# An eigensolver and two graph layers on eight cores: the Householder loop with its matrix turned over and Q on TensorE, a two-round eigenvalue search, a split wy product

## The chip, the cores and the metric

The kernel runs on 8 cores of one Trainium2 chip. The batch of 128 graphs is split: each core takes 16 graphs of 120 nodes and 512 features, and computes the eigenvectors, which all graphs share, for itself. The metric is the device time of the slowest core in microseconds.

## The reference

The parts that the change touches are these. `A` is one 120 x 120 adjacency matrix; `x` holds 128 graphs.

```python
h = relu(layernorm(x))
Ln = dinv[:, None] * (diag(degv) - A) * dinv[None, :]
_, U = eigh(Ln)                                   # 120 eigenvectors
agg = einsum('vn,bvd->bnd', U, h)
out = relu(agg @ W1 + b1) @ W2 + b2
g_x = maxpool2(conv(out, g_w, g_b)); theta_x = conv(out, th_w, th_b); phi_x = maxpool2(conv(out, ph_w, ph_b))
y = softmax(theta_x @ phi_x) @ g_x
z = batch_norm(conv(y, wo_w, wo_b)) + out
x = x + einsum('nv,bvd->bnd', U, z) + z
# second layer, on h = relu(layernorm(x)):
A_l = relu(zn @ zn.T), zn = normalized h @ W_lang.T;  A_g = exp(-dist(h @ W_grav.T) / 2)
x = x + (w * causal(A_l) + (1 - w) * causal(A_g)) @ (h @ W_V.T) @ W_O.T
```

## The kernel before

A core's program has four stretches, one behind the other.

**Householder loop.** `Ln` is made tridiagonal in STEPS = 118 steps, each a `for j in range(STEPS)` in the blocks of TensorE, VectorE, ScalarE and GpSimd. The engines meet by semaphores (the dictionary `hh`), one count per step. Every partition holds the same pivot row (`row_even` and `row_odd` in turn), so that scalars of the step are there on all partitions as 120 x 1 columns. A step runs so. VectorE sums the squares of the row (line 474, `junk`) and ScalarE takes the root (line 364, `norm`). From it VectorE makes `nbeta` (line 493), and from this the vector `vcol` (498), the pair `off`, `ab` and its reciprocal (504). GpSimd adds `nbeta` to the head of the row (line 207, `v0`). TensorE multiplies the matrix by the row (line 259, into `hh_y`, started before `nbeta` is there) and by `vcol` (line 263, `hh_p`). VectorE sums `y` times the row (508, `junk_y`), ScalarE scales `y` (372, `ys`) and the row (373, `vn_row`), and VectorE writes the next row (525) and `u_row` (528). TensorE then updates the matrix in PSUM by a rank two product (lines 271, 275, 276), and ScalarE copies it back to SBUF (378, `mat`), for the next line 259. The matrix Q that gathers the reflections (`qt`) is updated aside: product by `vcol` on TensorE (268), scaled on ScalarE (382, `q_add`), subtracted on GpSimd (195). A float32 product is two passes, `x2` in the rows. Idle products (line 63, `hh_warm`) are put in by hand, five per step.

**Eigenvalue search.** For each of 120 eigenvalues the signs of pivots at a set of shifts are counted, and the interval is narrowed: one round with GRID = 16 shifts and ROUNDS = 2 with 2 x SHIFTS = 24. A round is 59 rows, each of two reciprocals (line 655) and two fused operations (line 658) of half the width, in two groups that overlap. After a round TensorE counts signs (305) and pairs the halves (309), which VectorE reads (681). Beside the rounds the other engines do side work that the layers need later (`beside_round`, table `SIDE_OF`): layer norm, transpose and W1 product of the 16 graphs, and 5 preparations of weights. TensorE's instructions of a round's side work stand ahead of that round's counting. Then VectorE picks the vectors' parts (720, 723) and solves them in SOLVES = 5 times (778 to 781).

**Layers.** From 481 us the two layers run over quads of graphs, pipelined in software, most of it on TensorE. In the first layer line 1514 multiplies the softmax's output (`prob_t`, two tiles of 512 columns) by `gt` in full float32, per graph two products of two passes (`x4` in a row of the chain). Line 1526 is a product in three passes, from operands that are split into a high and a low part. ScalarE brings one tile of `prob_t` and `gt` from PSUM (lines 1653, 1643), VectorE the other tile (1775).

## Time and profile before

| | |
|---|---|
| median of 3 runs (slowest core) | 821.16 us (820.91 to 821.27) |
| profiled execution: span of the slowest core, on which all rows below are | 830.6 us (its only own time) |
| spans of the 8 cores in it | 812.6 to 830.6 us |
| Householder loop, line 474 of the first step to that of the last | 8.7 to 328.8 us |
| search and solves | to 473.7 us |
| layers | from 481 us |
| TensorE busy | 748.3 us, 90% |
| VectorE busy | 649.5 us, 78% |
| ScalarE busy | 337.4 us, 41% |
| GpSimd busy | 201.7 us, 24% |

Busy time is of the whole span; idle products count as busy.

### The profile page before, as it was taken

Reading aid. Unit: us, or ns where it says so; the run is one execution under the profiler, and the core shown is the slowest. Engines: PE = TensorE matmul, PEld = TensorE weight load, DVE = VectorE, ACT = ScalarE, POOL = GpSimd, SP = SyncE. Lnnn points to the kernel's source line nnn. Section 1 sums busy time; section 2 is a strip of 40 time slices with the busy share of each in tenths; the row PEclk is TensorE's granted clock in tenths of the full one; section 3 lists DMA queues with packets and bytes.
Section 4 is the critical chain, followed back from the end, with each engine's and each line's share of the span. In section 5 each row is a group of like instructions: output and inputs, shape, how many; then the busy total and the mean of one; then the engine's idle time right before and its main releaser. Section 6 shows DMA issues by size and latency. Waiting matters only on the chain. (4 is left out here: it accounts for less than half of the span.)

```text
span 830.6 us, 15524 instructions; the slowest of 8 cores (812.6 to 830.6 us)
## 1 busy us (share of the span) xinstructions
PE 748.3 (90%) x3960; PEld 528.6 (64%) x3960; DVE 649.5 (78%) x4407; ACT 337.4 (41%) x1070; POOL 201.7 (24%) x709
## 2 busy tenths in 40 slices
PE   8899999999999999657686888999999999999897
PEld 5666666676777777444534654567766766776485
DVE  7999999999999999999998855643675367546515
ACT  3444444444444444464616023433343324433321
POOL 3555555554444444230201000000000000000000
PEclk9999999999999999878687678888999999999999
DMA  8500000000000000012100030000003000300101
GB/s 172 123 1 2 2 2 2 2 2 2 2 2 2 2 2 2 12 40 66 38 1 0 1 96 0 1 1 0 1 1 95 0 2 4 92 1 0 48 1 48
DMA packets 11219, 18.06 MB, mean 22 GB/s; under 512 B 2441, under 2 KB 3075, under 8 KB 11131
## 3 DMA queue, kind: packets, MB, share of 16 engines
q1 hardware_dynamic: 11131, 17.07, 8.1%
q8 instruction: 32, 0.52, 0.3%
q14 instruction: 56, 0.46, 0.2%
HBM read 13.14 MB, written 3.93 MB: 21 GB/s over the span
## 5 line engine op out<-in xcount | busy, mean ns | idle before, releaser
L63 PE MATMUL hh_warm<-idle 128*128 128x256 bf16 x682 | 122.0, 287 | 0.0
L63 PEld LDWEIGHTS hh_warm<-idle 128*128 128x128 bf16 x682 | 60.6, 103 | 19.2 <-issue 0.4
L372 ACT ACTIVATE y_scaled<-hh_y,off_and_ab_inv 120x119 f32<-120x119 f32 (+58 forms) x118 | 36.7, 311 | 74.1 <-DVE junk_y L508 74.1
L1434 POOL TENSOR_TENSOR rs<-ve,half_power 120x1 f32<-120x1 f32 x16 | 8.8, 548 | 231.8 <-DVE ve L1791 231.8
L658 DVE SCALAR_TENSOR_TENSOR pivot_table<-q_inv,fold_noff,pivot_table 120x12 f32<-120x12 f32 (+1 forms) x354 | 64.5, 224 | 0.0
L275 PE MATMUL hh_matrix<-u_row,vn_row 1*120 1x120 f32 x236 | 55.4, 314 | 8.3 <-DVE u_row L528 5.2
L364 ACT ACTIVATE hh_c_norm<-hh_c_s,half_power 120x1 f32<-120x1 f32 x118 | 34.8, 295 | 61.7 <-DVE junk L474 61.7
L655 DVE RECIPROCAL q_inv<-pivot_table 120x12 f32<-120x12 f32 (+1 forms) x354 | 59.6, 209 | 0.1
L275 PEld LDWEIGHTS hh_matrix<-u_row,vn_row 1*120 1x120 f32 x236 | 33.5, 179 | 39.0 <-DVE u_row L528 39.0
L195 POOL TENSOR_TENSOR qt<-qt,q_add 120x120 f32<-120x120 f32 x118 | 53.3, 452 | 12.2 <-ACT q_add L382 5.8
L259 PE MATMUL hh_y<-mat_a,hh_c_xcol 120*120 120x120 f32 x236 | 55.6, 318 | 0.4 <-POOL hh_c_xcol L203 0.4
L259 PEld LDWEIGHTS hh_y<-mat_a,hh_c_xcol 120*120 120x120 f32 x236 | 34.1, 183 | 18.9 <-ACT mat_a L378 11.2
L271 PE MATMUL hh_matrix<-mat_a,ident 120*120 120x120 f32 x236 | 44.7, 271 | 0.0
L276 PE MATMUL hh_matrix<-vn_row,u_row 1*120 1x120 f32 x236 | 43.9, 265 | 0.0
L382 ACT ACTIVATE q_add<-hh_r,hh_c_vcn 120x120 f32<-120x120 f32 x118 | 41.8, 355 | 0.0
L378 ACT ACTIVATE mat_a<-hh_matrix 120x118 f32<-120x118 f32 (+58 forms) x118 | 25.9, 220 | 39.1 <-PE hh_matrix L276 39.1
L1120 PE MATMUL lap_s<-w,front_ht 128*120 128x128 f32 x128 | 24.5, 352 | 18.6 <-ACT y_all L1074 18.2
L1648 ACT ACTIVATE prob<-bank,nmax 128x256 f32<-128x256 f32 x64 | 29.5, 471 | 24.3 <-DVE nmax L1763 24.1
L1686 ACT ACTIVATE z_t<-bank 128x480 f32<-128x480 f32 x32 | 18.0, 575 | 50.5 <-PE bank L1554 25.0
L1120 PEld LDWEIGHTS lap_s<-w,front_ht 128*120 128x120 f32 x128 | 21.1, 246 | 22.6 <-issue 22.0
L1514 PE MATMUL bank<-prob_t,gt 128*120 128x512 f32 x64 | 33.0, 641 | 2.3 <-issue 1.5
L271 PEld LDWEIGHTS hh_matrix<-mat_a,ident 120*120 120x120 f32 x236 | 34.6, 187 | 0.0
(495 smaller groups left out, 2097.2 us busy)
## 6 DMA issues: line engine op xcount, KB each, us to landing
front_x<-in_x SPq DMA_DIRECT2D x1, 3840.0 KB, 24.0
x<-in_x SPq DMA_DIRECT2D x16, 240.0 KB, 5.4
out<-x SPq DMA_DIRECT2D x16, 240.0 KB, 2.6
raw<-in_L_gnn_W_lang SPq DMA_DIRECT2D x1, 1024.0 KB, 6.6
raw<-in_L_gnn_W_grav SPq DMA_DIRECT2D x1, 1024.0 KB, 5.5
raw<-in_L_gnn_W_O SPq DMA_DIRECT2D x1, 1024.0 KB, 7.2
raw<-in_L_gnn_W_V SPq DMA_DIRECT2D x1, 1024.0 KB, 10.2
w<-in_L_gnn_W SPq DMA_DIRECT2D x2, 256.0 KB, 24.3
```

The costliest lines, as they stand in the source:

```text
L63: nc.tensor.matmul(bank[:, 0:WARM_COLUMNS], idle[:, 0:P], idle[:, 0:WARM_COLUMNS], start=True, stop=True)
L195: G.tensor_tensor(qt[:, :], qt[:, :], q_add[:, :], ALU.subtract).then_inc(hh["qt"], 1)
L259: nc.tensor.matmul(ps_y[0:N, 0:N], c["xcol"][:, 0:1].to_broadcast([N, N]), mat[:, 0:N], start=True, stop=True).then_inc(hh["y"], 1)
L271: nc.tensor.matmul(ps_m[0:N, 0:N], ident[0:N, 0:N], mat[:, 0:N], start=True, stop=False)
L275: nc.tensor.matmul(ps_m[0:N, 0:N], vn_row[:, :], u_row[:, 0:N], start=False, stop=False)
L276: nc.tensor.matmul(ps_m[0:N, 0:N], u_row[:, :], vn_row[:, 0:N], start=False, stop=True).then_inc(hh["upd"], 1)
L364: A(c["norm"][:, :], c["s2"][:, :], ACT.Sqrt, bias=keep.half_power[0:N, 4:5]).then_inc(hh["norm"], 1)
L372: A(ys[:, rest], ps_y[0:N, rest], ACT.Copy, scale=pair_inv[:, 0:1]).then_inc(hh["ys"], 1)
L382: A(q_add[:, :], ps_r[0:N, 0:N], ACT.Copy, scale=c["vcn"][:, 0:1]).then_inc(hh["qm"], 1)
L655: V.reciprocal(qinv[g][:, 0:per], table[:, i - 1, part[g]]).then_inc(s_inv[g], 1)
L658: V.scalar_tensor_tensor(table[:, i, part[g]], qinv[g][:, 0:per], fold_e2[:, i - 1:i], table[:, i, part[g]], ALU.mult, ALU.add).then_inc(s ...
L1120: last = nc.tensor.matmul(front.yb[0:N, 0:HID], htf[g % 2][:, c, :], w1[:, c, :], start=(c == 0), stop=(c == DC - 1))
```

## The change

It has three parts.

*The loop.* The matrix is turned over: the row that step `j` takes is the last live one, so the live part is always rows and columns 0 to `live(j) - 1`. Products are as wide as the live part, and the stationary tile as well, down to 66 columns (`tile_rows`). The update is three products, row by `less_p` (a scaled copy of `p`), `less_p` by row, and row by `w_row`; only the last depends on the step's last scalar, `w`. The root is taken by GpSimd (`pow`) and not by ScalarE. Q is updated in PSUM: `old_q` brings it in by a product with the identity, `turn_q` adds the rank one term, and ScalarE copies it back (`take_q`). The product `y` is made twice, one copy for VectorE and one for ScalarE. The head of `p` gets a product of one column (`p_head`). VectorE has 19 operations in a step where it had 22. The idle products are 2 per step up to step 61, then 4; a few more stand ahead of the loop.

*The search.* It has rounds of 32 and 32 shifts where it had 16, 24 and 24, and 7 solves where it had 5. Side work is cut finer: graphs 0 to 6 with 17 steps of weight preparation stand ahead of the first round's counting, graphs 7 to 13 with 12 steps ahead of the second's, graphs 14 and 15 behind.

*The layers.* The product of line 1514 is split as that of line 1526 is, for all but the first quad (12 of 16 graphs): ScalarE writes the high parts (both tiles of `prob_t`, and `gt`), and VectorE gets the low parts by subtraction (both tiles, and `gt`).

```diff
-GRID = 16
-SHIFTS = 12
-ROUNDS = 2
-SOLVES = 5
+GRID = 32
+SHIFTS = 16
+ROUNDS = 1
+SOLVES = 7
...
+WEIGHT_STEPS = [(0, s) for s in range(8)] + [(1, s) for s in range(8)] + [(2, s) for s in range(4)] \
+    + [(3, s) for s in range(8)] + [(4, 0)]
+AT_BEGIN = 3
+GRAPHS_OF = [range(0, 7), range(7, 14), range(14, B)]
+def steps_beside(g):
+    return WEIGHT_STEPS[AT_BEGIN + 2 * g:AT_BEGIN + 2 * g + 2]
...
+WARM_STEP = [(0, 2, 0, 0), (0, 3, 1, 0)]
+NARROW_FROM = 62
...
+FULL_TILE = 66
+WARM_SOLVES, WARM_SIGNS, WARM_TAIL, WARM_END, WARM_LAST = 50, 12, 18, 6, 3
...
+def live(j):
+    return N - 1 - j
+def tile_rows(rows):
+    return max(rows, FULL_TILE)
...
+                G.tensor_tensor(c["norm"][:, :], c["s2"][:, :], keep.half_power[0:N, 1:2], ALU.pow).then_inc(hh["norm"], 1)
...
+            def turn_matrix(j):
...
+                nc.tensor.matmul(ps_m[0:rows, 0:left], x[:, 0:rows], less_p[:, 0:left], start=False, stop=False)
+                nc.tensor.matmul(ps_m[0:rows, 0:left], less_p[:, 0:rows], x[:, 0:left], start=False, stop=False)
...
+                nc.tensor.matmul(ps_m[0:rows, 0:left], x[:, 0:rows], w_row[:, 0:left], start=False, stop=True)\
+                    .then_inc(hh["upd"], 1)
+            def old_q(j):
...
+                nc.tensor.matmul(ps_q[0:rows, 0:N], ident[0:N, 0:rows], qt[:, :], start=True, stop=False)
+            def turn_q(j):
...
+                nc.tensor.matmul(ps_q[0:rows, 0:N], rowx[j % 2][:, 0:rows], r_row[:, :], start=False, stop=True)\
+                    .then_inc(hh["q_new"], 1)
...
+                before_u, before_q, before_p, after_r = WARM_STEP[j >= NARROW_FROM]
...
+                    old_q(j - 1)
+                    warm(before_u)
+                    turn_matrix(j - 1)
+                    warm(before_q)
+                    turn_q(j - 1)
...
+                xcol, rest = c["xsum"][:, 0:1].to_broadcast([N, N]), slice(0, live(j))
+                nc.tensor.matmul(ps_y[0:N, rest], xcol, mat[:, rest], start=True, stop=True).then_inc(hh["y"], 1)
+                nc.tensor.matmul(ps_y2[0:N, rest], xcol, mat[:, rest], start=True, stop=True).then_inc(hh["y_again"], 1)
+                warm(before_p)
...
+                nc.tensor.matmul(ps_h[0:FULL_TILE, 0:1], vcol, mat[:, live(j) - 1:live(j)], start=True, stop=True)\
+                    .then_inc(hh["p_head"], 1)
+                nc.tensor.matmul(ps_p[0:FULL_TILE, rest], vcol, mat[:, rest], start=True, stop=True).then_inc(hh["p"], 1)
...
+                nc.tensor.matmul(ps_m[0:rows, 0:left], ident[0:N, 0:rows], mat[:, 0:left], start=True, stop=False)
...
-                nc.tensor.matmul(ps_m[0:N, 0:N], ident[0:N, 0:N], mat[:, 0:N], start=True, stop=False)
-                warm(2)
...
-                nc.tensor.matmul(ps_m[0:N, 0:N], vn_row[:, :], u_row[:, 0:N], start=False, stop=False)
-                nc.tensor.matmul(ps_m[0:N, 0:N], u_row[:, :], vn_row[:, 0:N], start=False, stop=True).then_inc(hh["upd"], 1)
-                warm(3)
+                nc.tensor.matmul(ps_r[0:FULL_TILE, 0:N], vcol, qt[:, :], start=True, stop=True).then_inc(hh["r"], 1)
+                warm(after_r)
...
+                for g in GRAPHS_OF[section]:
...
+                            prep.pe[weight](pe, step)
...
+                    if g + 1 < B:
+                        front.pe_begin(pe, g + 1)
+                    beside = steps_beside(g)
+                    for weight, step in beside[:1]:
+                        prep.pe[weight](pe, step)
+                    front.pe_graph(pe, g)
+                    for weight, step in beside[1:]:
+                        prep.pe[weight](pe, step)
...
+            def row_for_q(j):
...
+                A(r_row[0:1, :], ps_r[0:1, 0:N], ACT.Copy, scale=pair_invs[j % 2][0:1, 1:2]).then_inc(hh["r_row"], 1)
+            def take_matrix(j):
...
+                A(mat[0:left, 0:left], ps_m[0:left, 0:left], ACT.Copy).then_inc(hh["mat"], 1)
+            def take_q(j):
...
+                A(qt[0:live(j), :], ps_q[0:live(j), 0:N], ACT.Copy).then_inc(hh["qt"], 1)
...
+                A(c["square"][:, :], rowx[j % 2][:, live(j) - 1:live(j)], ACT.Square, bias=nudge[:, 0:1]).then_inc(hh["square"], 1)
...
+                    row_for_q(j - 1)
+                    take_matrix(j - 1)
...
+                    take_q(j - 1)
...
+                A(ys[:, rest], ps_y2[0:N, rest], ACT.Copy, scale=pair_inv[:, 0:1]).then_inc(hh["ys"], 1)
...
+                A(less_p[0:1, rest], ps_p[0:1, rest], ACT.Copy, scale=pair_inv[0:1, 1:2]).then_inc(hh["less_p"], 1)
...
+                V.scalar_tensor_tensor(nbeta, c["norm"][:, :], NUDGE, c["way"][:, :], ALU.max, ALU.mult).then_inc(hh["nbeta"], 1)
...
+                    .then_inc(hh["ab"], 1)
...
+                V.scalar_tensor_tensor(vcols[j % 2][:, :], ident[0:N, head], nbeta, c["xsum"][:, :], ALU.mult, ALU.add)\
+                    .then_inc(hh["vcol"], 1)
...
-                V.scalar_tensor_tensor(u_row[:, rest], x[0:1, rest], c["nh"][0:1, 0:1], ps_p[0:1, rest],
...
+                V.tensor_scalar(w_row[0:1, rest], x[0:1, rest], c["nh"][0:1, 0:1], pair_inv[0:1, 1:2], ALU.mult, ALU.mult).then_inc(hh["w"], 1)
...
+                            if plain:
+                                last = nc.tensor.matmul(bB[0:N, :], gts[i % 2][:, mc, :], probt[:, mc, :],
+                                                        start=(mc == 0), stop=(mc == MC - 1))
+                            else:
+                                last = three(bB[0:N, :], [part[:, mc, :] for part in gt_parts[i % 2]],
+                                             [part[:, mc, :] for part in probt_parts], mc == 0, mc == MC - 1)
...
+                            for mc, bk in enumerate((bD, bE)):
...
+                                A(probt_parts[0][:, mc, :], bk[:, :], ACT.Copy).then_inc(L[f"pt_hi{mc}"], 1)
...
+                        V.tensor_tensor(gt_parts[i % 2][1][:, :, :], bB[:, 0:MC * N].rearrange("p (c n) -> p c n", c=MC),
+                                        gt_parts[i % 2][0][:, :, :], ALU.subtract).then_inc(L["gt"], 1)
...
+                                V.tensor_tensor(probt_parts[1][:, mc, :], bk[:, :], probt_parts[0][:, mc, :], ALU.subtract)\
+                                    .then_inc(L[f"ptc{mc}"], 1)
```

`three` is there before (line 1523 to 1527): three products of the parts high by high, low by high, high by low.

TensorE, one step of the Householder loop before (`hh_matrix` is the matrix in PSUM):

```order
L259 MATMUL hh_y<-mat_a,hh_c_xcol 120x120
L263 MATMUL hh_p<-mat_a,v_column_odd 120x120
L268 MATMUL hh_r<-qt,v_column_odd 120x120
L271 MATMUL hh_matrix<-mat_a,ident 120x120
L63 MATMUL hh_warm<-idle 128x256 x2
L275 MATMUL hh_matrix<-u_row,vn_row 120x120
L276 MATMUL hh_matrix<-vn_row,u_row 120x120
L63 MATMUL hh_warm<-idle 128x256 x3
```

The same of the program after, from the `y` products of step 1 on to the end of step 1's update; `lap_t` is now the second `y`, `lap_s` the head of `p`, `lap_d` the matrix Q in PSUM:

```order
L291 MATMUL hh_y<-mat_a,hh_c_xsum 120x118
L292 MATMUL lap_t<-mat_a,hh_c_xsum 120x118
L297 MATMUL lap_s<-mat_a,v_column_odd 66x1
L299 MATMUL hh_p<-mat_a,v_column_odd 66x118
L301 MATMUL hh_matrix<-mat_a,ident 117x117
L305 MATMUL hh_r<-qt,v_column_odd 66x120
L268 MATMUL lap_d<-qt,ident 118x120
L259 MATMUL hh_matrix<-less_p_row,row_odd 117x117
L260 MATMUL hh_matrix<-row_odd,less_p_row 117x117
L262 MATMUL hh_matrix<-w_row,row_odd 117x117
L82 MATMUL hh_warm<-idle 128x256 x2
L274 MATMUL lap_d<-r_row,row_odd 118x120
```

Five real products and five idle ones per step become eleven real ones (one of a single column) and two idle ones, and the products with `less_p` stand ahead of the one that needs `w_row`.

GpSimd, step 1 of the loop before:

```order
L201 TENSOR_TENSOR hh_c_alpha<-row_odd,nudges 120x1
L203 TENSOR_TENSOR hh_c_xcol<-hh_c_xsum,nudges 120x1
L207 TENSOR_TENSOR row_odd<-hh_c_alpha,hh_c_nbeta 120x1
L195 TENSOR_TENSOR qt<-qt,q_add 120x120
L212 TENSOR_TENSOR hh_c_vcn<-v_column_odd,off_and_ab_inv 120x1
```

And after, where line 217 is the root and line 220 adds to the row's head:

```order
L208 TENSOR_TENSOR scal<-scal,half_power 120x1
L217 TENSOR_TENSOR hh_c_norm<-hh_c_s,half_power 120x1
L220 TENSOR_TENSOR row_even<-row_even,off_and_ab 120x1
L217 TENSOR_TENSOR hh_c_norm<-hh_c_s,half_power 120x1
L220 TENSOR_TENSOR row_odd<-row_odd,off_and_ab 120x1
L217 TENSOR_TENSOR hh_c_norm<-hh_c_s,half_power 120x1
```

GpSimd keeps two operations of a single column per step; the root is new among them and stands ahead of the head's addition, and the 120 x 120 subtraction for Q is gone.

TensorE, end of the side work ahead of the first round's counting, before (lines 1108 and 1120 are graphs, 1201 to 1208 weights, 305 and 309 the counting):

```order
L1120 MATMUL lap_s<-w,front_ht 120x128 x4
L1108 MATMUL lap_t<-ident,front_h 128x120 x4
L1120 MATMUL lap_s<-w,front_ht 120x128 x4
L1108 MATMUL lap_d<-ident,front_h 128x120 x4
L1120 MATMUL lap_s<-w,front_ht 120x128 x4
L305 MATMUL hh_matrix<-negative_pivots,pair_bf 120x480 x2
L309 MATMUL hh_warm<-middle_pivot,pair 120x16
L314 MATMUL hh_y<-counts_low,only_here 120x16 x2
L318 MATMUL hh_y<-ones_bf,all_below 120x1 x2
L1201 MATMUL hh_p<-raw 128x128 x4
```

And after, the beginning of the side work behind the loop (1170 and 1180 graphs, 1264 to 1271 weights):

```order
L1264 MATMUL hh_p<-raw 128x128 x4
L1264 MATMUL hh_r<-raw 128x256 x4
L1271 MATMUL hh_p<-ml_hi,minus_ident_twice 128x128
L1170 MATMUL lap_t<-ident,front_h 128x120 x4
L1170 MATMUL lap_d<-ident,front_h 128x120 x4
L1264 MATMUL hh_p<-raw 128x384 x4
L1180 MATMUL lap_s<-w,front_ht 120x128 x4
L1269 MATMUL hh_r<-ml_hi,minus_ident 128x128
L1271 MATMUL hh_r<-ml_hi,minus_ident_twice 128x128
L1170 MATMUL lap_t<-ident,front_h 128x120 x4
L1264 MATMUL hh_r<-raw 128x512 x4
L1180 MATMUL lap_s<-w,front_ht 120x128 x4
```

Steps of the weights now alternate with those of graphs, and seven graphs instead of five stand ahead of the first counting.

## Rows read from the trace of the kernel before

**Rows 1.** First line of the profile's page, the slowest core.

```profile
span 830.6 us, 15524 instructions; the slowest of 8 cores (812.6 to 830.6 us)
```

**Rows 2.** The instructions of line 474, odd steps: duration min/median/max in ns, first and last start.

```profile
L474 DVE SCALAR_TENSOR_TENSOR junk<-row_odd x59: 147/202/262, 12.1 to 328.8; 120x118 f32<-120x118 f32 x1, 120x116 f32<-120x116 f32 x1, 120x114 f32<-120x114 f32 x1, 120x112 f32<-120x112 f32 x1
```

**Rows 3.** Timeline of a middle step: start and duration in us, engine, line, reason of idling.

```profile
121.06 0.22 DVE L474 SCALAR_TENSOR_TENSOR junk<-row_even 120x81 f32<-120x81 f32 x1
...
121.92 0.21 DVE L493 SCALAR_TENSOR_TENSOR hh_c_nbeta<-hh_c_s2sign,hh_c_inv,hh_c_nsign 120x1 f32<-120x1 f32 x1
...
122.19 0.47 PE L259 MATMUL hh_y<-mat_a,hh_c_xcol 120*120 120x120 f32 x2
122.22 0.19 POOL L207 TENSOR_TENSOR row_even<-hh_c_alpha,hh_c_nbeta 120x1 f32<-120x1 f32 x1 [0.49 <-DVE hh_c_nbeta L493]
...
122.73 0.24 DVE L508 SCALAR_TENSOR_TENSOR junk_y<-hh_y,row_even 120x81 f32<-120x81 f32 x1
...
123.81 0.22 DVE L474 SCALAR_TENSOR_TENSOR junk<-row_odd 120x80 f32<-120x80 f32 x1
...
123.94 0.46 PE L275 MATMUL hh_matrix<-u_row,vn_row 1*120 1x120 f32 x2
...
124.14 0.28 PEld L276 LDWEIGHTS hh_matrix<-vn_row,u_row 1*120 1x120 f32 x2
...
124.54 0.50 PE L63 MATMUL hh_warm<-idle 128*128 128x256 bf16 x3
```

**Rows 4.** Timeline, a late step with 17 columns left, to the next one.

```profile
290.53 0.16 DVE L474 SCALAR_TENSOR_TENSOR junk<-row_even 120x17 f32<-120x17 f32 x1
...
292.19 0.18 DVE L508 SCALAR_TENSOR_TENSOR junk_y<-hh_y,row_even 120x17 f32<-120x17 f32 x1
...
293.07 0.16 DVE L474 SCALAR_TENSOR_TENSOR junk<-row_odd 120x16 f32<-120x16 f32 x1
```

**Rows 5.** Timeline, the loop's first product by the row.

```profile
9.55 0.75 PE L259 MATMUL hh_y<-mat_a,hh_c_xcol 120*120 120x120 f32 x2 [0.39 <-POOL hh_c_xcol L203]
```

**Rows 6.** Timeline, GpSimd's powers behind the loop, and one beside a wide VectorE operation.

```profile
335.05 0.55 POOL L1061 TENSOR_TENSOR front_rstd<-front_eps,half_power 120x1 f32<-120x1 f32 x1
...
336.88 1.16 DVE L648 TENSOR_TENSOR pivot_table<-fold_diag,shifts 120x960 f32<-120x960 f32 x1
...
337.50 0.58 POOL L1057 TENSOR_TENSOR front_var<-front_square,half_power 120x1 f32<-120x1 f32 x1 [1.49 <-ACT front_squares L1048]
```

**Rows 7.** Timeline, first and last search rows of rounds, the count, two solves.

```profile
338.31 0.36 DVE L658 SCALAR_TENSOR_TENSOR pivot_table<-q_inv,fold_noff,pivot_table 120x8 f32<-120x8 f32 x2
...
368.09 0.36 DVE L658 SCALAR_TENSOR_TENSOR pivot_table<-q_inv,fold_noff,pivot_table 120x8 f32<-120x8 f32 x2
...
417.15 0.37 DVE L658 SCALAR_TENSOR_TENSOR pivot_table<-q_inv,fold_noff,pivot_table 120x12 f32<-120x12 f32 x2
...
448.82 0.37 DVE L658 SCALAR_TENSOR_TENSOR pivot_table<-q_inv,fold_noff,pivot_table 120x12 f32<-120x12 f32 x2
...
454.51 0.18 DVE L681 TENSOR_SCALAR total<-hh_warm 120x24 f32<-120x24 f32 x1 [1.98 <-PE hh_warm L309]
...
466.11 0.16 DVE L778 SCALAR_TENSOR_TENSOR middle_part<-inward,middle_pair 120x2 f32<-120x2 f32 x1
...
467.64 0.16 DVE L778 SCALAR_TENSOR_TENSOR middle_part<-inward,middle_pair 120x2 f32<-120x2 f32 x1
```

**Rows 8.** Window over two search rounds: stretch, length; PE, PEld, DVE, ACT, POOL busy; PEclk; DMA.

```profile
332.70:409.20 76.50, 49.65 (x224) 36.95 (x223) 75.49 (x533) 43.56 (x126) 19.47 (x72) 0.80 0.14 42
```

**Rows 9.** Windows in the loop and in the layers, same columns.

```profile
120.00:180.00 60.00, 58.21 (x376) 41.27 (x374) 58.32 (x555) 29.27 (x110) 33.03 (x112) 1.00 0.01 2
588.20:666.40 78.20, 76.25 (x362) 54.28 (x361) 47.10 (x124) 29.22 (x76) 3.21 (x5) 1.00 0.10 26
```

**Rows 10.** The chain that ended last, in the second layer: start, length, engine, line, instructions.

```profile
629.58 2.79 PE bank L1526 x12
...
635.91 1.72 PE bank L1514 x4
```

475 lines of the change are left out of this document (241 added, 234 removed).

## The prediction

> **What bounds the kernel now.** I read the page's head first [rows 1]: the slowest core takes 830.6 us, 9.4 more than the median of 821.16. I sum on this core and take the difference off the median. One line then splits the span: the first operation of the Householder step runs from 8.7 to 328.8, so 117 steps take 320.1 us, 2.74 each [rows 2]. The search ends with the solves near 474, the layers take the rest.
>
> In the loop the timeline shows what one step waits for [rows 3]. From the sum of squares at 121.06 to the next at 123.81 are 2.75. Two paths join in it. The first is all scalars: root, `nbeta` at 121.92 (0.86 from the start), `junk_y` at 122.73 (1.67), then the next row at 123.81 (1.08 more). The second is the matrix: `u_row`, then lines 275 and 276, ScalarE's copy, line 259 at 122.19. The product by the row lies ahead of `junk_y` (122.19 + 0.47 = 122.66, 0.07 early), so both paths bind almost together. TensorE is no bound by count: five products at 0.20 (276 starts 0.20 behind 275) and five idle ones at 0.11 or so (`x3` takes 0.50, of which I take 0.17 as the last one's way out) are 1.55 of 2.75. Its busy time in a window, 58.21 of 60.00 [rows 9], says less, since the modelled ends cover waits. A late step goes from 290.53 to 293.07, 2.54, with `junk_y` at 1.66 [rows 4]. So the part up to `junk_y`, the head, does not shrink with the columns (1.67, 1.66), and the part behind it, the tail, does (1.08, 0.88).
>
> In the search VectorE is the bound, busy 75.49 of 76.50 where TensorE is busy 49.65 [rows 8]. In the layers it is TensorE, 76.25 of 78.20 [rows 9].
>
> **The loop, per step.** *Root on GpSimd.* Before, with ScalarE's root, `nbeta` stands at 0.86. No row before has a root on GpSimd inside the loop; the nearest is `pow` on one column, 0.55 [rows 6]. Squares 0.22, 0.09 to be seen, 0.55, and 0.05 to `nbeta`: 0.91, say 0.90. Bounds: at 0.19, what GpSimd's addition takes [rows 3], 0.54 and the other scalars would bind at about 0.7; held up as the 0.58 against 0.19 of [rows 3, 6] but by a shorter operation (R2), 1.05. *Behind `nbeta`.* Its duration is 0.15 instead of 0.21 since it has no column of scalars to fetch but constants (the nearest rows with constants, line 490 at 124.54, show 0.15), 0.09 to reach GpSimd, the head's addition 0.19, 0.05 to VectorE: `junk_y` at 0.90 + 0.48 = 1.38, against 1.67. It was later before since VectorE ran four operations in between (498 to 504) and since `y` itself came at 1.60; I take it that both now fit in the 0.48. *Tail.* `junk_y`, the scaling of `y`, the next row: same operations, 1.08. That gives 2.46 against 2.75, 0.29 less. Late the squares take 0.16 for 0.22: `nbeta` at 0.85, `junk_y` 1.33, tail 0.88, so 2.21 against 2.54, 0.33 less.
>
> *Does the matrix keep up?* Behind the last scalar now stands one product instead of two: 0.20 less on that path. It bound with 0.07 to spare, so 2.75 - 0.07 - 0.20 = 2.48, level with the scalars' 2.46. I therefore take 0.27 for the mean step and not 0.31; the bounds are 0.20 (only the product is gained) and 0.33.
>
> *Does TensorE keep up?* Eleven products at 0.20 and two idle at 0.11 are 2.42 of 2.46: TensorE is full. It fits since only one product of the eleven waits for the step's last scalar: in the queue (the TensorE rows of the change) the identity's, Q's and both of `less_p` stand ahead of `w_row`'s. From step 62 it is 11 x 0.20 + 4 x 0.11 = 2.64 if nothing gets cheaper, more than 2.21. But then both passes stream under 58 columns instead of 120 and the stationary tile has 66 columns. The row shows the load at 0.28 for two passes of 120 columns, the product 0.46 [rows 3]. No narrow tile stands in the trace. If load and stream shrink with columns, 0.20 becomes about 0.13, and the step 11 x 0.13 + 0.44 = 1.9 to 2.0: under 2.21. If nothing shrinks, 2.64. I take the former, since the load is over half of the pitch and both shrink.
> On the load, the Trainium skill ("TensorE: Matmul & The Clock Gate", LDWEIGHTS (loading the stationary operand)) says that its time goes with the columns of the stationary tile and not with the contraction. [rows 3] agree as far as they go: the load of 1 x 120 takes the 0.28 of 120 x 120. By that rule the load falls to 66/120 of itself, and the sum stays as it is.
>
> *Sum of the loop.* 118 x 0.27 = 31.9 less. In front stand four more idle products and one more real one, and the first steps are dearer, since a product takes 0.75 there [rows 5] and there are eleven instead of five: 1.5 more. ScalarE's square, its two copies for Q and `y`'s second product lie in the waits: ScalarE gets six operations of 0.24 to 0.35, 1.8 of 2.46. If that cover goes, each costs its 0.3. Q's update lags a step and nobody waits for it before line 305's `r`, which stands last. **Loop: -30.4.**
>
> **The search.** A round goes: from the first row of the first round to that of the third (338.31 to 417.15) are 78.84, 39.4 for each of two rounds; bounds 38.4 and 40.4, by the rows' share of 8 and 12 columns. With it goes the wait of 1.98 at 454.51, where VectorE waited for the third round's side work [rows 7]. Added: the first round has 16 columns per group for 8, the second 16 for 12. Rows take (368.09 - 338.31)/58 = 0.513 at 8 and (448.82 - 417.15)/58 = 0.546 at 12 [rows 7], so 0.033 per four columns: 59 x (0.066 + 0.033) = 5.8. The tables of differences (1.16 at 960 elements [rows 6]) double and grow by a third: 1.7. More chunks of signs for TensorE, read behind the round: 1.3 by my count of half a product's wait each. Picking and its like, 1.1. Two more solves at 467.64 - 466.11 = 1.53: 3.1. Sum: -41.4 + 5.8 + 1.7 + 1.3 + 1.1 + 3.1 = -28.4.
> *Side work, which loses cover.* The first two sections held 11 graphs and two of five weights, and TensorE was busy 49.65 in them [rows 8]. Now the first section holds 7 graphs and 17 of 29 steps. A graph is at most 49.65/11 = 4.5 of it; with the weights' part I put it at half, 2.3, so four graphs fewer leave 40 us of work. VectorE asks for the count after its preparation behind the loop (338.31 - 331.3 = 7.0), 59 rows at 0.58 = 34.2 and the ends, 1.5: 42.7. So it is in time only if TensorE is nearly always busy. The finer cutting has a step of weights to put into the waits of each graph. I allow 0 to 2.5 late, the upper end a little over the 1.98 of [rows 7], and take 0.4, nearer to none, since 40 is under 42.7. **Search: -28.**
>
> **The layers.** A graph's wy product is 1.72 now; six passes at 2.79/12 = 0.2325 are 1.40 [rows 10]: 0.32 less, in 12 graphs 3.9. The gain is TensorE's, which bounds [rows 9]. ScalarE is busy 29.22 of 78.20 and VectorE 47.10, so the copies and subtractions have room on the average (some 1.3 more per graph each), but now the second tile waits for two operations in a row, where it waited for one. I give back a quarter: **-3.**
>
> **Sum.** -30.4 - 28 - 3 = -61.4 from 830.6 is 769.2; from the median, 821.2 - 61.4 = 759.8, **760**.
>
> **The rivals.**
> *R1, late steps bound by TensorE (10%).* For it: 2.64 by count, and no narrow tile in the trace. Against: the load has over half of the pitch. 56 steps x (2.64 - 2.21 less some slack, 0.37) = 21: 781.
> *R2, the root on GpSimd is held up (8%).* In [rows 6] a one-column power on GpSimd starts at 337.50 and ends at 338.08, 0.04 behind VectorE's operation of two inputs that fills 336.88 to 338.04. In the loop VectorE's operation on two inputs beside the root is `junk_x` (0.23). Each step up to 0.15 more: 118 x 0.15 = 18, 778.
> The Trainium skill ("GPSIMD Engine Reference", 1. Specifications) says that GpSimd shares its SBUF interfaces with VectorE and contends with VectorE instructions that have two SBUF inputs; the ends in [rows 6] lie together as it would have them. It speaks against a root on GpSimd.
> *R3, side work pushes out the search (5%).* For it: before, TensorE was busy only 49.65 of 76.50 beside two rounds, and still one section of the three came late by 1.98 [rows 7, 8]: its waits for ScalarE are as long as its work. If the finer cutting doesn't fill them at all, the first section takes 40 x 76.50/49.65 = 62; half filled, 51 instead of 42.7, 9 late. The second, with as many graphs and fewer steps, is late by as much, and what is then left behind the solves costs some 7. That is +25, 785.
> *R4, the layers give nothing back (8%).* If ScalarE's and VectorE's two operations in a row cost 0.5 per graph more than the product gives: +6 to 7, 767.
> *Slower than before (2%).* One mechanism: the full queue of TensorE in the loop at the granted clock's low level, 1.2 GHz. The product takes 0.75 at the start and 0.47 later [rows 3, 5]; if its pitch doubles with the clock, a step is 2 x 2.42 = 4.8, 2.4 over my forecast of 2.46, and 61.4/2.4 = 26 such steps decide. For it: beside the search the granted clock was 0.80 on the mean [rows 8], so it does fall on this core. Against it: it was 1.00 in the loop [rows 9], where TensorE has less to do than it will have.
> *The change does nothing (1%).* A loss I don't see would have to eat just the gain: the search's round goes in any case.
>
> **How the numbers follow.** Forecast as it stands 66%, its own range 751 to 769 (loop's step +-0.06, 7 us; side work 2.5; layers 3). With R1, R2 and R4 the range to 781 holds some 85%; below, a root at 0.19 or narrow products that speed the late steps past 2.21 would give 0.1 per step more, to 746. I take 745 to 781. What a measurement of this kernel can tell from no change is 0.2%, 1.6 us. Faster by more: all but the last two, 97%; same 1%; slower 2%.
>
> **What would show it.** After, the first operation of the step should have a pitch of 2.45 to 2.5 in the middle and 2.2 late; the root should start 0.31 behind it and take 0.55; `nbeta` at 0.90, `junk_y` at 1.38. If the late pitch is 2.6 and TensorE without idle time, R1. If the root takes 0.7, R2. Behind the loop, the wait of VectorE's `total` should be under 2.5 in both rounds; rows 0.58. In the layers the wy product should be 1.40 for 12 graphs and the stretch of a quad 1.3 shorter; idle time ahead of line 1586 by the low part is R4. The prediction is wrong if these times hold and the span is not near 769 on a core with the clock of this one.

## The result, and the profile after

The changed kernel takes 766.8 us (median of 5 runs, 757.56 to 785.68), the kernel before 821.27 beside it. The ratio is 0.9276, its 95% interval 0.9217 to 0.9334: between 6.7% and 7.8% faster. The spread is wider than before, since the granted clock of TensorE beside the search and at the layers' start differs from run to run and core to core, and the ratio is taken from the two runs of five in which neither half of the chip was slower than the other, 757.56 and 766.8. Cores of the changed kernel at the full clock take about 755. 760 was forecast, with 745 to 781 as the range.

The head of the page of after, the slowest core (core 1), answers to [rows 1]:

```profile
span 765.0 us, 16617 instructions; the slowest of 8 cores (754.8 to 765.0 us)
## 1 busy us (share of the span) xinstructions
PE 710.1 (93%) x4904; PEld 561.9 (73%) x4904; DVE 600.4 (78%) x3830; ACT 376.5 (49%) x1201; POOL 128.1 (17%) x360
```

The slowest core went from 830.6 to 765.0, 65.6 less, where the sum said 61.4. By stage, with the marks of the forecast (first and last first-operation of the loop's steps, last solve, first product by W2, end), on the slowest cores and on core 4, whose layers ran at the full granted clock in both:

| stretch | slowest: before, after | core 4: before, after | forecast |
|---|---|---|---|
| start | 8.7, 9.2 | 8.6, 8.9 | +1.5, with the first steps |
| loop | 320.1, 287.9 | 318.9, 288.2 | -31.9 |
| search and solves | 143.6, 117.5 | 141.5, 114.3 | -28 |
| signs, to the first product by W2 | 9.8, 10.8 | 9.5, 11.4 | 0 |
| layers | 348.3, 339.7 | 334.1, 332.7 | -3 |

The loop is the forecast's. The search gives 26 to 27 and not 28, the stretch of the signs loses 1 to 2 that I had not seen, and the layers give 1.4 of 3 where the clock is full. That the slowest core gained 8.6 there is the clock: 0.80 in the first 79 us of the layers before, 0.90 now. Before, that core's granted clock read 0.81 from 490 to 580 us; now it reads 0.81 up to 463 us and 1.00 behind.

The line that answers to [rows 2]:

```profile
L534 DVE SCALAR_TENSOR_TENSOR junk<-row_odd x59: 141/201/261, 12.3 to 297.0; 120x118 f32<-120x118 f32 x1, 120x116 f32<-120x116 f32 x1, 120x114 f32<-120x114 f32 x1, 120x112 f32<-120x112 f32 x1
```

A middle step, the timeline of core 1, answers to [rows 3]. `junk` opens the step, L217 is the root, L553 `nbeta`, L291 `y`, L220 the head, L568 `junk_y`, L428 the scaling of `y`, L580 `nh`, L585 the next row:

```profile
115.73 0.22 DVE L534 SCALAR_TENSOR_TENSOR junk<-row_even 120x79 f32<-120x79 f32 x1
...
116.04 0.55 POOL L217 TENSOR_TENSOR hh_c_norm<-hh_c_s,half_power 120x1 f32<-120x1 f32 x1 [1.51 <-DVE junk L534]
...
116.62 0.16 DVE L553 SCALAR_TENSOR_TENSOR off_and_ab<-hh_c_norm,hh_c_way 120x1 f32<-120x1 f32 x1
116.64 0.40 PE L291 MATMUL hh_y<-mat_a,hh_c_xsum 120*120 120x79 f32 x2
...
116.86 0.19 POOL L220 TENSOR_TENSOR row_even<-row_even,off_and_ab 120x1 f32<-120x1 f32 x1 [0.27 <-DVE off_and_ab L553]
...
117.16 0.24 DVE L568 SCALAR_TENSOR_TENSOR junk_y<-hh_y,row_even 120x79 f32<-120x79 f32 x1
...
117.35 0.33 ACT L428 ACTIVATE y_scaled<-lap_t,off_and_ab_inv 120x79 f32<-120x79 f32 x1 [0.39 <-PE lap_t L292]
...
117.65 0.20 DVE L580 SCALAR_TENSOR_TENSOR hh_c_nh<-lap_s,hh_c_turn,hh_c_vyi 1x1 f32<-1x1 f32 x1
...
117.80 0.30 DVE L585 SCALAR_TENSOR_TENSOR row_odd<-row_even,hh_c_nt,y_scaled 120x79 f32<-120x79 f32 x1
...
118.25 0.22 DVE L534 SCALAR_TENSOR_TENSOR junk<-row_odd 120x78 f32<-120x78 f32 x1
```

`nbeta` stands at 0.89 (forecast 0.90), `junk_y` at 1.43 (1.38), the tail is 1.09 (1.08), the step 2.52 (2.46). `y` is done at 117.04, 0.12 ahead of `junk_y`; the head's addition ends 0.11 ahead. The 0.12 is not room: in experiment 7, where `y` is plainly the late one, it ends 0.12 ahead as well. The head's addition can end closer, 0.03 ahead of `junk_y` in the late step below. So in the middle steps it is `y`, the matrix path, that `junk_y` waits for, though by less than a tenth. A late step, which answers to [rows 4]:

```profile
256.83 0.16 DVE L534 SCALAR_TENSOR_TENSOR junk<-row_odd 120x20 f32<-120x20 f32 x1
...
256.84 0.27 PE L260 MATMUL hh_matrix<-row_even,less_p_row 120*66 120x20 f32 x2
...
256.96 0.29 PE L262 MATMUL hh_matrix<-w_row,row_even 120*66 120x20 f32 x2
...
258.12 0.18 DVE L568 SCALAR_TENSOR_TENSOR junk_y<-hh_y,row_odd 120x20 f32<-120x20 f32 x1
...
259.06 0.16 DVE L534 SCALAR_TENSOR_TENSOR junk<-row_even 120x19 f32<-120x19 f32 x1
```

`junk_y` at 1.29 (1.33) and a pitch of 2.23 (2.21). The narrow products stand 0.12 apart where wide ones stood 0.20 apart [rows 3]; I had put 0.13. But only six of the eleven are narrow on both sides. The two `y` products keep a stationary tile of 120 columns and the three for Q stream 120 columns; those stand 0.19 to 0.24 apart in this step.

The search on core 1, beside [rows 7]:

```profile
307.22 0.38 DVE L714 SCALAR_TENSOR_TENSOR pivot_table<-q_inv,fold_noff,pivot_table 120x16 f32<-120x16 f32 x2
...
347.69 0.19 DVE L737 TENSOR_SCALAR total<-hh_warm 120x32 f32<-120x32 f32 x1 [3.27 <-PE hh_warm L347]
...
354.83 0.38 DVE L714 SCALAR_TENSOR_TENSOR pivot_table<-q_inv,fold_noff,pivot_table 120x16 f32<-120x16 f32 x2
...
388.43 0.38 DVE L714 SCALAR_TENSOR_TENSOR pivot_table<-q_inv,fold_noff,pivot_table 120x16 f32<-120x16 f32 x2
```

A row takes (388.43 - 354.83)/58 = 0.579, as forecast. The first round's count comes 3.27 late on this core, in time on cores 4, 6 and 7, and 0.37 to 2.86 late on the others. A window over the first round of the changed kernel, columns as in [rows 8], on core 1:

```profile
299.70:347.50 47.80, 40.10 (x180) 28.58 (x178) 44.13 (x282) 32.66 (x97) 15.89 (x55) 0.79 0.13 45
```

The same on core 4:

```profile
299.70:344.30 44.60, 37.01 (x180) 26.46 (x178) 44.01 (x279) 32.87 (x102) 14.96 (x56) 0.89 0.14 48
```

The same products took 40.10 at a mean granted clock of 0.79 (core 1, at 0.81 with a stretch at 0.50) and 37.01 at 0.89 (core 4, at 1.00 with stretches at 0.50): the side work was 40 as I said, and whether it is in time hangs on the clock.

The stretch of the signs, timeline of core 4, in the kernel before. L352 (L389 after) is the last product by the signs, L63 (L82) are idle products:

```profile
473.78 1.58 PE L63 MATMUL hh_y<-idle 128*128 128x256 bf16 x13
...
476.18 0.47 PE L352 MATMUL hh_matrix<-sign_scale,z_back 120*120 120x120 f32 x2 [0.81 <-DVE sign_scale L832]
```

And in the changed kernel, where L892 is VectorE's copy of U:

```profile
417.65 2.58 PE L82 MATMUL hh_y<-idle 128*128 128x256 bf16 x12
...
420.50 0.37 PE L389 MATMUL hh_matrix<-sign_scale,z_back 120*120 120x120 f32 x2
...
420.91 0.28 DVE L892 COPY u<-hh_matrix 120x120 f32<-120x120 f32 x1 [2.22 <-PE hh_matrix L389]
```

An idle product takes 2.58/12 = 0.21, before 1.58/13 = 0.12. They are still in the queue when the signs are ready, and VectorE waits 2.22 us for a product that stands behind them. The granted clock reads 0.50 from 413.3 to 419.8 us on this core. So products that are there to hold the clock are late because it has fallen.

In the layers, a window of one quad of graphs on core 4 before, columns as in [rows 9]:

```profile
586.00:664.15 78.15, 76.19 (x361) 54.24 (x360) 47.11 (x124) 29.27 (x76) 3.21 (x5) 1.00 0.09 26
```

And after:

```profile
529.40:606.95 77.55, 75.08 (x370) 55.65 (x369) 50.64 (x132) 31.21 (x81) 3.22 (x5) 1.00 0.09 26
```

TensorE has 1.11 less to do in four graphs and the quad is 0.60 shorter.

### The profile page after: what moved, and what is told of

The parts are those of the page before. It is cut to its first block and busy times, and to the rows that moved or that the text cites. A ratio compares the mean times of both kernels' runs of the same rounds, so it can differ in the third digit from the quotient of the medians.

```text
span 765.0 us, 16617 instructions; the slowest of 8 cores (754.8 to 765.0 us)
## 1 busy us (share of the span) xinstructions
PE 710.1 (93%) x4904; PEld 561.9 (73%) x4904; DVE 600.4 (78%) x3830; ACT 376.5 (49%) x1201; POOL 128.1 (17%) x360
## 5 line engine op out<-in xcount | busy, mean ns | idle before, releaser
L217 POOL TENSOR_TENSOR hh_c_norm<-hh_c_s,half_power 120x1 f32<-120x1 f32 x118 | 65.5, 555 | 171.0 <-DVE junk L534 171.0
L82 PE MATMUL hh_warm<-idle 128*128 128x256 bf16 x421 | 78.5, 283 | 0.0
L428 ACT ACTIVATE y_scaled<-lap_t,off_and_ab_inv 120x119 f32<-120x119 f32 (+58 forms) x118 | 37.0, 314 | 38.1 <-PE lap_t L292 31.6
L82 PEld LDWEIGHTS hh_warm<-idle 128*128 128x128 bf16 x421 | 43.7, 116 | 3.0
L291 PE MATMUL hh_y<-mat_a,hh_c_xsum 120*120 120x119 f32 (+58 forms) x236 | 45.1, 272 | 0.6 <-DVE junk_x L537 0.3
L714 DVE SCALAR_TENSOR_TENSOR pivot_table<-q_inv,fold_noff,pivot_table 120x16 f32<-120x16 f32 x236 | 44.2, 229 | 0.0
L292 PE MATMUL lap_t<-mat_a,hh_c_xsum 120*120 120x119 f32 (+58 forms) x236 | 43.8, 266 | 0.0
L711 DVE RECIPROCAL q_inv<-pivot_table 120x16 f32<-120x16 f32 x236 | 43.7, 227 | 0.1
L268 PE MATMUL lap_d<-qt,ident 120*66 120x120 f32 (+27 forms) x236 | 43.5, 266 | 0.0
L291 PEld LDWEIGHTS hh_y<-mat_a,hh_c_xsum 120*120 120x120 f32 x236 | 33.5, 180 | 12.4 <-issue 9.3
L401 ACT ACTIVATE r_row<-hh_r,off_and_ab_inv 1x120 f32<-1x120 f32 x118 | 39.8, 337 | 0.1
L431 ACT ACTIVATE less_p_row<-hh_p,off_and_ab_inv 1x119 f32<-1x119 f32 (+58 forms) x118 | 35.9, 304 | 2.8 <-PE hh_p L299 0.3
L1564 PE MATMUL bank<-psi,xo 121*128 121x256 f32 x128 | 31.9, 393 | 0.9 <-ACT psi L1714 0.9
```

The source lines that it names most:

```text
L82: nc.tensor.matmul(bank[:, 0:WARM_COLUMNS], idle[:, 0:P], idle[:, 0:WARM_COLUMNS], start=True, stop=True)
L217: G.tensor_tensor(c["norm"][:, :], c["s2"][:, :], keep.half_power[0:N, 1:2], ALU.pow).then_inc(hh["norm"], 1)
L268: nc.tensor.matmul(ps_q[0:rows, 0:N], ident[0:N, 0:rows], qt[:, :], start=True, stop=False)
L291: nc.tensor.matmul(ps_y[0:N, rest], xcol, mat[:, rest], start=True, stop=True).then_inc(hh["y"], 1)
L292: nc.tensor.matmul(ps_y2[0:N, rest], xcol, mat[:, rest], start=True, stop=True).then_inc(hh["y_again"], 1)
L401: A(r_row[0:1, :], ps_r[0:1, 0:N], ACT.Copy, scale=pair_invs[j % 2][0:1, 1:2]).then_inc(hh["r_row"], 1)
```

## The experiments

Twelve kernels, each the changed kernel with one edit, but for the ninth, which takes back the whole search, and the eleventh with three. Unless told otherwise undisturbed cores are read, those whose granted clock never reads 0.81; in the changed kernel these are cores 2 to 7, with loop 287.9 to 288.2, search and solves 114.3 to 115.6, signs 9.9 to 11.4, layers 332.7 to 334.0. Its cores differ by what they lose between the last two: 11.4 goes with 332.7, 9.9 with 334.0.

**1. The wy product in full float32 everywhere.**

```diff
-                    plain = m < QUAD
+                    plain = True
```

> The changed kernel with the wy product in full float32 in all 16 graphs, as before; loop and search stay changed. Read on a core whose granted clock is undisturbed, from the first product of the hidden layer by W2 to the end of the span, where the changed kernel has 332.7 us. First theory: a quad of four graphs gained only 0.60 by the split (77.55 instead of 78.15), as 1.12 of TensorE's busy time went and 0.5 of idle time came; undone, this stretch grows by 1.4 to 1.8, to 334.1 to 334.5, and the loop and the search stay within 0.3. Rival: the split gives the 0.32 per graph that I forecast (3.9 in all) and something else in the layers lost 2.5; then the stretch is about 336.6.

Measured: a quad lies between the first products by W2 of two graphs that are four apart, here on core 5:

```profile
500.02 1.02 PE L1540 MATMUL bank<-w,hid 128*120 128x512 f32 x2
...
578.18 1.02 PE L1540 MATMUL bank<-w,hid 128*120 128x512 f32 x2
```

78.16 again, against 77.52 in the changed kernel (500.39 to 577.91 on core 7). The split gives 0.6 in a quad, 0.15 per graph: the first theory holds. The stretch itself says the same where cores with a clock of 1.00 in the first 79 us of it are compared: 333.5 to 334.5 here (six cores), 332.7 to 333.1 in the changed kernel (five), 1.2 apart on the mean. That is a little under the 1.4 to 1.8 that the theory said.

**2. More idle products beside the solves.**

```diff
-WARM_SOLVES, WARM_SIGNS, WARM_TAIL, WARM_END, WARM_LAST = 50, 12, 18, 6, 3
+WARM_SOLVES, WARM_SIGNS, WARM_TAIL, WARM_END, WARM_LAST = 92, 12, 18, 6, 3
```

> The changed kernel with 92 idle products beside the solves for 50. In the changed kernel the 50 end 4.5 us before TensorE's next work, the granted clock is then 0.57, and the 18 idle products behind the signs take 0.21 each instead of 0.11 and stand in the queue ahead of the last product by the signs, which VectorE awaits for 2.2 us. First theory: with the gap filled they take 0.11 again, and the stretch from the last solve to the first product by W2 falls from 11.4 to about 9.5 to 9.9; the total is 1.5 to 1.9 shorter. Rival: the stretch is longer because the vectors are now turned by ScalarE ahead of TensorE's transpose and the clock has no part in it; it stays within 0.3 of 11.4.

Measured: the stretch of the signs is 9.5 to 9.6, as before the change. But on core 6 these rows stand behind it:

```profile
422.78 1.72 PE L1545 MATMUL bank<-xo,ph_t 121*128 121x512 f32 x2 [1.24 <-DVE xo L1835]
424.29 1.92 PE L1548 MATMUL bank<-xo,g_t 121*128 121x512 f32 x2
```

The product by `g_t` takes 1.92 where it took 1.02, and the next graph starts 9.1 later, not 7.7. Spans are 753.9 to 756.9, at most 0.9 under the changed kernel's undisturbed ones. So the cause of the late sign product is the clock, as said, but on seven of the eight cores the first graph takes 9.0 to 9.3 instead of 7.6, so 1.4 to 1.7 of the 1.9 are lost again one stretch on, and the total was wrongly expected. Core 0 keeps the gain: its first graph takes 7.6, its layers 332.7.

**3. The wy product's first passes wait only for the high part.**

```diff
-                            pe.wait_ge(L[f"ptc{mc}"], n)
+                            if plain:
+                                pe.wait_ge(L[f"ptc{mc}"], n)
+                            else:
+                                pe.wait_ge(L[f"pt_hi{mc}"], n - QUAD)
...
+                                nc.tensor.matmul(bB[0:N, :], gt_lo, pt_hi, start=False, stop=False)
+                                pe.wait_ge(L[f"ptc{mc}"], n)
+                                last = nc.tensor.matmul(bB[0:N, :], gt_hi, pt_lo, start=False, stop=(mc == MC - 1))
```

> The changed kernel, where the wy product's first two passes (of the high part) wait only for the high part, and the third for the low part. First theory: the 0.15 of idle time per graph ahead of wy is VectorE's subtraction of the low part; it goes, and the layers' stretch falls from 332.7 to 330.9 to 331.5. Rival: the wait only moves to the third pass or to the product behind, since the chain from the transposed softmax to z binds; the stretch stays within 0.3.

Measured: layers 332.7 to 333.0 on the five cores with a full clock at their start (335.0 to 335.1 on the three others, whose first graph takes 9.0 instead of 7.6), a quad 77.5 to 77.6 as before. The idle time ahead of wy falls from 0.6 to 0.1 in a quad, and nothing is gained: the rival holds. The split's missing half is not the wait that the row names. The waits of TensorE in one quad say where the idle time went. In the changed kernel (core 4) and here (core 1), ahead of the same product of the second layer (us in total, times, longest):

```profile
PE bank L1663 <- DVE work_a L1968: 0.2, 1, 0.2
...
PE bank L1670 <- DVE work_a L1975: 0.7, 1, 0.7
```

It moved to a wait for VectorE's `work_a`, and TensorE's idle time in the quad, 2.4, is nearly the 2.5 of the changed kernel. There VectorE has 3.5 more to do in a quad than before the change (50.64 for 47.11), so its chain is the likely bound; no run shows it.

**4. Sixteen shifts in the first round.**

```diff
-GRID = 32
+GRID = 16
```

> The changed kernel with 16 shifts for 32 in the first round (the second stays at 32). VectorE's part of the first round becomes shorter by 59 x 0.066 = 3.9, 1.0 for the table and some 0.9 for the signs, 5.8 in all. First theory: TensorE's side work of the first section, which is 0 late at a granted clock of 0.89 and 3.3 late at 0.79, binds then, and the search falls by 1.5 at most (VectorE waits some 4 to 5 us for the pairing product where it waited for none). Rival: VectorE alone sets the round, the search falls by 5 to 6.

Measured: search and solves 111.0 to 113.9, so 0.4 to 3.3 less than 114.3, and 2.9 or more on five of the eight cores. The wait for the count is there, on core 2:

```profile
343.87 0.17 DVE L737 TENSOR_SCALAR total<-hh_warm 120x16 f32<-120x16 f32 x1 [5.48 <-PE hh_warm L347]
```

Side work binds the first round: VectorE waits 2.5 to 5.5, and what a core gains is the 5.8 less its wait. That is up to twice the 1.5 I allowed. The rival's 5 to 6 didn't come.

**5. Stationary tiles of 120 columns.**

```diff
-FULL_TILE = 66
+FULL_TILE = 120
```

> The changed kernel with stationary tiles of 120 columns throughout (66 at the least before), while the moving side keeps narrowing. First theory: a product's pitch goes with the load of the stationary tile, so late steps become bound by TensorE at 11 x 0.20 + 4 x 0.11 = 2.64 instead of 2.2 to 2.4, and the loop (288 us) grows by 10 to 18. Rival: scalars bind with enough room, the loop stays within 2.

Measured on core 1: loop 319.2, 31 more, search 119.5. A window in the late part, columns as in [rows 9]:

```profile
220.00:280.00 60.00, 60.00 (x589) 59.39 (x588) 50.95 (x499) 35.23 (x136) 16.97 (x46) 1.00 0.01 2
```

TensorE has no idle time, and the pitch is 2.62 to 2.71, the 2.64 of the count. I expected 10 to 18 more since I counted the tiles of the update alone; the products by `vcol` had 66 columns from the first step on, so early steps lose 0.1 to 0.25 too. Late in the loop the granted clock falls on every core, first on core 6 (305 us), last on cores 1 and 3 (323 us), although TensorE is never idle in these windows. On core 6:

```profile
280.00:297.00 17.00, 17.00 (x170) 16.82 (x170) 13.96 (x140) 9.83 (x38) 4.90 (x14) 1.00 0.01 2
300.00:340.00 40.00, 40.00 (x239) 39.07 (x238) 20.47 (x206) 14.00 (x57) 6.64 (x18) 0.57 0.00 1
```

There a step took 4.90, and loops reach from 319.2 to 335.7 by core. On core 1 only the last step is longer by it (4.31 for 2.61), so nearly all of the 31 is the tile's: cutting the stationary tile is worth as much as the whole gain of the loop.

**6. The root on ScalarE.**

```diff
-                G.tensor_tensor(c["norm"][:, :], c["s2"][:, :], keep.half_power[0:N, 1:2], ALU.pow).then_inc(hh["norm"], 1)
...
+                act.wait_ge(hh["sq"], n)
+                A(c["norm"][:, :], c["s2"][:, :], ACT.Sqrt, bias=keep.half_power[0:N, 4:5]).then_inc(hh["norm"], 1)
```

> The changed kernel with the root back on ScalarE, behind the square and ahead of the copy for Q's row (GpSimd keeps the head's addition). First theory: the two paths of a step are level and ScalarE is in the second; the root is 0.25 shorter, but pushes the copy for Q's row, Q's product that stands ahead of y in TensorE's queue, and the matrix's copy by 0.3 and more, so a step grows by 0.2 to 0.4 and the loop by 25 to 45. Rival: only the scalars bind, a step loses 0.25 and the loop 25 to 30.

Measured: loop 304.1, 16 more; between the two theories. One step on core 2 (L418 is the root, L548 the last scalar ahead of `nbeta`, L552 `nbeta`, L288 `y`):

```profile
119.82 0.22 DVE L533 SCALAR_TENSOR_TENSOR junk<-row_even 120x79 f32<-120x79 f32 x1
...
120.09 0.29 ACT L418 ACTIVATE hh_c_norm<-hh_c_s,half_power 120x1 f32<-120x1 f32 x1
120.29 0.34 ACT L398 ACTIVATE r_row<-hh_r,off_and_ab_inv 1x120 f32<-1x120 f32 x1
...
120.51 0.15 DVE L548 SCALAR_TENSOR_TENSOR hh_c_s2m<-hh_c_mask,hh_c_s 120x1 f32<-120x1 f32 x1
...
120.70 0.16 DVE L552 SCALAR_TENSOR_TENSOR off_and_ab<-hh_c_norm,hh_c_way 120x1 f32<-120x1 f32 x1
...
120.95 0.34 PE L288 MATMUL hh_y<-mat_a,hh_c_xsum 120*120 120x79 f32 x2
...
121.40 0.24 DVE L567 SCALAR_TENSOR_TENSOR junk_y<-hh_y,row_even 120x79 f32<-120x79 f32 x1 [0.19 <-PE hh_y L288]
```

The root is there at 0.56 instead of 0.86, and `nbeta` still starts at 0.88: VectorE's own scalars end just there. So GpSimd's slower root costs nothing. What it buys is ScalarE's time: `y` starts at 1.13 instead of 0.91 and `junk_y` waits for it, 1.58 instead of 1.43.

**7. All three update products behind the last scalar.**

```diff
                 pe.wait_ge(hh["less_p"], j + 1)
+                pe.wait_ge(hh["w"], j + 1)
```

> The changed kernel where all three update products wait for the last scalar row w, instead of the third alone. First theory: the matrix path is nearly level with the scalars, so two more products behind the wait make y 0.3 to 0.4 later and the step 0.15 to 0.35 longer: the loop grows by 18 to 40. Rival: the matrix path has room (y ends well ahead of its reader), the loop stays within 3.

Measured: loop 322.4, 34 more; the first theory, at its upper side. The step of 79 columns on core 3, where `nbeta` stands at 0.90 as in the changed kernel:

```profile
128.83 0.22 DVE L534 SCALAR_TENSOR_TENSOR junk<-row_even 120x79 f32<-120x79 f32 x1
...
130.08 0.40 PE L291 MATMUL hh_y<-mat_a,hh_c_xsum 120*120 120x79 f32 x2
...
130.60 0.24 DVE L568 SCALAR_TENSOR_TENSOR junk_y<-hh_y,row_even 120x79 f32<-120x79 f32 x1 [0.36 <-PE hh_y L291]
```

`y` starts at 1.25 instead of 0.91 and `junk_y` at 1.77 instead of 1.43, 0.12 behind the end of `y`. That alone is the loop of before.

**8. No idle products in the steps.**

```diff
-WARM_STEP = [(0, 2, 0, 0), (0, 3, 1, 0)]
+WARM_STEP = [(0, 0, 0, 0), (0, 0, 0, 0)]
```

> The changed kernel without the idle products in the loop's steps (2 per step, 4 from step 62 on). First theory: TensorE isn't the bound, and eleven real products keep the granted clock where it is; the loop stays within 2 of 288. Rival one: TensorE was full in the first 60 steps, the loop falls by 0.1 per step there, 6 or more. Rival two: the clock falls in late steps, the rows show products of 0.75 and the loop grows by over 20.

Measured: pitches are the same to the hundredth up to step 80 (2.77, 2.65, 2.64, 2.61, 2.49, 2.45, 2.45, 2.34 over tens of steps). So rival one falls: TensorE, which I called full, was not. Then, on core 2:

```profile
220.00:230.00 10.00, 9.74 (x99) 8.47 (x98) 9.57 (x95) 6.74 (x26) 3.16 (x9) 1.00 0.00 2
230.00:236.00 6.00, 5.75 (x52) 5.13 (x51) 5.66 (x57) 3.80 (x16) 1.69 (x5) 0.85 0.01 4
236.00:242.00 6.00, 6.00 (x41) 5.53 (x39) 3.53 (x36) 2.49 (x10) 1.27 (x4) 0.50 0.00 0
```

The granted clock goes to 0.50, 1.2 GHz, and stays there to the loop's end; a step takes 3.46, and the loop 320.8. The other cores fall between 219 and 234 us, with loops of up to 328.7. Rival two came, at 33 to 41.

**9. The search of before.** Rounds of 16, 24 and 24 shifts, 5 solves, 76 idle products.

```diff
-GRID = 32
-SHIFTS = 16
-ROUNDS = 1
-SOLVES = 7
+GRID = 16
+SHIFTS = 12
+ROUNDS = 2
+SOLVES = 5
...
-GRAPHS_OF = [range(0, 7), range(7, 14), range(14, B)]
+GRAPHS_OF = [range(0, 5), range(5, 10), range(10, 15), range(15, B)]
...
-WARM_SOLVES, WARM_SIGNS, WARM_TAIL, WARM_END, WARM_LAST = 50, 12, 18, 6, 3
+WARM_SOLVES, WARM_SIGNS, WARM_TAIL, WARM_END, WARM_LAST = 76, 12, 18, 6, 3
```

> The changed kernel with the search of before: rounds of 16, 24 and 24 shifts, 5 solves, 76 idle products beside them, side work in sections of 5, 5 and 5 graphs with the fine cutting kept. First theory: the parts of the change add up, so the stretch from the loop's end to the last solve goes back from 114.4 to 141 to 142 and the loop stays at 288; the sign part goes back to 9.5, the total grows by 26. Rival: the search gained part of its 27 from the finer cut side work, which stays here, and the stretch is below 140.

Measured: search and solves 141.3 to 141.4, loop 287.9. The parts add up, and the finer side work has no share in the 27. But the total grew by 34 on core 4, not 26: the layers take 340.6 to 346.2, on all eight cores. The window over their first part, on core 4:

```profile
448.50:500.00 51.50, 45.06 (x151) 25.95 (x151) 29.56 (x75) 17.22 (x52) 1.65 (x3) 0.81 0.13 39
```

In the changed kernel that core had 1.00 there. From the last solves on the granted clock reads 0.81 up to 510 us on two cores and 548 us on six, as it did up to 580 us on the slowest core of before. Experiments 10 and 11, measured beside this one with the search of two rounds, have no 0.81 on any core. So with the old search comes a lower clock at the layers' start, but not always: four of the eight cores of before had 1.00 there. Which part of the old search goes with it, and why, no run shows.

**10. One y product**, which ScalarE reads behind VectorE.

```diff
-                nc.tensor.matmul(ps_y2[0:N, rest], xcol, mat[:, rest], start=True, stop=True).then_inc(hh["y_again"], 1)
...
-                act.wait_ge(hh["y_again"], n)
-                A(ys[:, rest], ps_y2[0:N, rest], ACT.Copy, scale=pair_inv[:, 0:1]).then_inc(hh["ys"], 1)
+                act.wait_ge(hh["vy"], n)
+                A(ys[:, rest], ps_y[0:N, rest], ACT.Copy, scale=pair_inv[:, 0:1]).then_inc(hh["ys"], 1)
```

> The changed kernel with the y product made once: ScalarE scales y from the bank that VectorE has read, and waits for VectorE's sum, as in the kernel before. First theory: the scaling starts 0.15 to 0.2 later, but VectorE's own chain (sum, vyi, nh) ends only 0.05 to 0.1 ahead of it, so a step grows by 0.05 to 0.12 and the loop by 5 to 14. Rival one: the second product loads a TensorE that is full; without it a step falls by up to 0.1 and the loop by up to 12. Rival two: the copy of y binds the tail, the step grows by the whole 0.2 and the loop by 20 or more.

Measured: loop 292.7 to 293.1, 4.7 to 5.2 more, at the low edge of the first theory. The scaling starts 0.15 later in a middle step, and the next row 0.06 later. Past step 80 pitches are within 0.02 of the changed kernel's. So the second `y` gives 0.04 per step, though TensorE does 0.2 more.

**11. The first round with 16 shifts, 92 idle products beside the solves, 16 behind the signs.**

```diff
-GRID = 32
+GRID = 16
...
-WARM_SOLVES, WARM_SIGNS, WARM_TAIL, WARM_END, WARM_LAST = 50, 12, 18, 6, 3
+WARM_SOLVES, WARM_SIGNS, WARM_TAIL, WARM_END, WARM_LAST = 92, 12, 18, 16, 3
```

> The changed kernel with 16 shifts in the first round, 92 idle products beside the solves and 16 for 6 behind the last product by the signs. First theory: the first round gives 2 to 3 on each core (3.6 to 5.5 of its gain is lost again to late side work), the first idle products give 1.9 ahead of the layers, and the second ones keep the granted clock at 1.00 in the first graph, where otherwise 1.4 of it is lost: 3.5 to 5 under the changed kernel's 755 on undisturbed cores. Rival: low clock merely moves to the next stretch with waits, and the total is 2 to 3 under.

Measured: median 756.19, lowest 755.66, spans in the profile 750.0 to 753.9. Against the changed kernel's 754.8 to 765.0 that is 4.8 less on the fastest core. The ratio to before is 0.9033 (0.8984 to 0.9083); the kernel before had a median of 835.56 beside this one and of 821.27 beside the changed one, so the two ratios can't be set side by side. The signs take 10.6, as the ten idle products more cost 1.1, and on core 4 the first graph runs at a clock of 1.00, the next one starting 7.6 later, and so on four others; on cores 2, 3 and 6 it is 9.2 to 9.3, so there the low clock came all the same. Between the two theories, then: some cores get what the first says, others what the rival says.

**12. Two idle products per step throughout.**

```diff
-WARM_STEP = [(0, 2, 0, 0), (0, 3, 1, 0)]
+WARM_STEP = [(0, 2, 0, 0), (0, 2, 0, 0)]
```

> The changed kernel with 2 idle products per step throughout, where it has 4 from step 62 on (one of them, at another place in the step, also goes). Without any idle product the granted clock fell to 0.50 at 236 us and stayed there, a step then took 3.46 instead of 2.3, and the loop grew by 33. First theory: the number of columns that TensorE streams in a late step is what holds the clock, and two idle products are too few for the narrowest steps only: the loop keeps its pitch past 236 us and falls to 3.5 somewhere behind, loop +5 to +30. Rival one: two are enough, the loop stays within 1 of 288. Rival two: the clock falls at the same place as without any, the loop grows by 33.

Measured: loops from 291.7 to 320.2, by core. Core 7 falls to the low level within this window:

```profile
240.00:260.00 20.00, 19.84 (x142) 19.18 (x140) 13.07 (x131) 9.03 (x36) 4.43 (x12) 0.55 0.01 2
```

Core 3 does so behind 280 us:

```profile
280.00:290.00 10.00, 10.00 (x107) 8.97 (x107) 9.67 (x104) 6.77 (x27) 2.98 (x9) 0.96 0.01 2
290.00:300.00 10.00, 10.00 (x69) 9.82 (x68) 5.83 (x61) 4.15 (x16) 2.18 (x6) 0.50 0.00 1
```

What the first theory forecast came, 4 to 32 more, and the place differs by core. Its reason, the number of columns, is not shown by this run: only idle products were taken away. At the low level a step takes 3.61. Up to its fall core 3 keeps the changed kernel's pitches (2.31, 2.30, 2.25 over tens of steps) with two idle products less in each step.

## Why the prediction was right, point by point, and where its steps missed

- **The loop's scalars** were right to 0.06: `nbeta` 0.89, `junk_y` 1.43, tail 1.09, step 2.52 for 2.46. The root took 0.555 on the mean of 118 (0.55 from [rows 6]). The bound below was wrong, though: I said that a faster root would let `nbeta` go down to 0.7. Experiment 6 has the root at 0.56 and `nbeta` at 0.88. VectorE's scalars and GpSimd's root end together, so there was no such gain to be had.
- **The matrix path** level with the scalars: right, and with it the choice of 0.27 per step over 0.31. Experiment 7 puts both products back behind the wait and gets 322.4, the loop of before; experiment 6 loses 16 by 0.2 on this path. `y` ends 0.12 ahead of its reader in the middle steps, as it does in these two experiments, so it has no room there; late, where `y` ends up to 0.17 ahead, the scalars bind.
- **TensorE full at 2.42 of 2.46**: wrong as a limit. Taking 2 idle products away changes no pitch (experiment 8). The pitch of 0.20 that I took for each product is that of 120 columns, and the live part is under that from the first step. For late steps I let all eleven products shrink to 0.13, and five did not: six at 0.12 to 0.14, five at 0.19 to 0.24 and four idle ones at 0.11 come to about 2.2 by my estimate from these rows, not 1.9 to 2.0, so there was hardly any slack under 2.21. Still it did not bind: with two idle products less the late pitch stays (experiment 12, up to the fall of the clock). R1 did not come, and experiment 5 shows it was real: with 120 columns in the tile the late pitch is 2.64 as counted and the loop loses all it gained. The Trainium skill ("TensorE: Matmul & The Clock Gate", LDWEIGHTS (loading the stationary operand)) says that the load goes with the tile's columns; the load of 66 columns takes 0.20 for two passes, that of 120 takes 0.28, so the trace agrees in direction; 66/120 of 0.28, as I worked out, would be 0.15.
- **What the idle products are for** was the step that failed most, though it didn't move the sum. I costed them as load (4 x 0.11 of 2.64). Without them, or with two, the granted clock falls in the narrow steps and 4 to 41 us are lost (experiments 8, 12). The mechanism of my slower rival is thus one edit away, in two forms. Without idle products a step takes 3.46, as a narrow product's pitch grows from 0.12 to some 0.23, and with two 3.61. With the full queue that the rival spoke of it came too, in experiment 5: TensorE has no idle time, the clock falls between 305 and 323 us, and a step takes 4.90 where I had put 4.8. Its chance of 2% rested on a clock of 1.00 in the loop of before, and nothing in that row says how near the fall is.
- **R2, the root held up**: did not come. The root takes 0.55 to 0.59 in all steps, 0.58 where rows are widest. The Trainium skill ("GPSIMD Engine Reference", 1. Specifications) names the contention for shared SBUF interfaces; if the 0.03 by which the root is longer in the first steps is that, it is all that the trace shows of it.
- **The start** was put at +1.5; the loop's first ten steps have a pitch of 2.77 against 3.25 (slowest cores) or 3.11 (core 4), and only 0.3 to 0.5 is lost ahead of them. The dearer first products did not bind there.
- **The search**: rows 0.579 as said. Experiment 9 puts it at 27.0 on a core without waits, where my sum, less the 1.98 and the 0.4 of waits that are not there, says 26.4. Side work was taken as 0.4 late and is 0 to 3.3: 37 to 40 of TensorE's work as said, but I did not let its time vary with the granted clock. R3 came in that small form only.
- **The stretch of the signs** was left out of the sum: 1.0 to 1.9 lost. Two more solves with 26 idle products fewer leave TensorE idle for 4.47 us, the clock falls to 0.50, and the idle products behind stand in the way (experiment 2).
- **The layers**: R4 came in part. I sized the split at 0.32 per graph with a quarter given back. It gives 0.15 (experiment 1). TensorE's time does fall by 0.28 per graph, as the six passes take 1.38 to 1.49 to the next product where I had 1.40. Half comes back as idle time, and not through the wait on the low part: without it the idle time stands ahead of a product that waits for VectorE (experiment 3). The share given back was the term that was mis-sized, half for a quarter; that VectorE's added work causes it is likely, and not shown.
- **The slowest core** gained 8.6 in its layers, which no term of mine had. That replaced what the search, signs and split fell short, so that the profiled core's 65.6 comes near the 61.4 is luck. On core 4 the terms can be compared cleanly: 57.2 measured. The sum without the 1.98 is 59.4. The median fell by 54.5, from 821.27 to 766.8, since in the median run two cores had a clock of 0.81 up to 463 us.

## What to carry to other kernels

Count a product by its own tile, not by the pitch of full ones: here narrowing the stationary side from 120 to 66 columns was worth 31 us, as much as the whole gain of the loop. The worths do not add up: the narrow tile (31), the two early update products (34) and the idle products (33 to 41) each take that whole gain with them when they alone are undone, so a gain like this one hangs on all of its parts at once. Before an idle product is taken out because it lies in the waits or seems to fill the queue, look at what the clock does in the narrowest stretch; and where idle products stand in a queue ahead of real ones, they become the wait as soon as the clock falls. A slower engine for a step of the chain is free as long as another engine's scalars end with it, and the gain is in what the faster engine can then do for the second path.

## What the runs showed of the hardware

- At the low granted clock (0.50 in the rows) a step of the loop with its eleven products, six of them narrow, took 3.46, against 2.3. The fall came in a loop in which TensorE was hardly idle: busy 9.74 of 10.00 us in the window before it on core 2, and between 219 and 234 us on the eight cores. With two idle products per step it came between 242 and 289 us on different cores of one run. In experiment 5 TensorE was busy 17.00 of 17.00 us before it, and it came all the same, between 305 and 323 us; there a step took 4.90, against 2.62.
- The granted clock can also read 0.81 for long stretches, on some cores only. In the changed kernel's profile cores 0 and 1 read 0.81 between the loop's end and 463 us, but for stretches at 0.50, while cores 2 to 7 ran the same program at 0.50 and 1.00. It is what makes core 1 the slowest: its search takes 117.5 and its layers 339.7, against 114.3 and 332.7 on core 4. A window on core 1; on core 4 the same window reads 1.00:

```profile
432.00:462.00 30.00, 26.87 (x88) 16.08 (x88) 16.44 (x35) 11.05 (x36) 0.55 (x1) 0.81 0.04 12
```

- In the changed loop four steps of every 32 are 0.2 to 0.34 longer than their neighbours, the same ones in experiments 9, 10 and 12: steps 23, 28, 32, 37, then 55, 60, 64, 69, then 87, 92, 96, 101, and step 5. At step 37 `nbeta` starts at 1.23 instead of 0.89. The trace names only the root as waited for, and that had ended 0.37 earlier. It costs 3.4 us in the loop (some 2.6 before, at other steps), and the cause is open.
